# Expert 0's weight split: six pieces between score copies and maxima instead of three at the tiles' ends

## The edit

The three copies and three subtractions become six each, of 128x1024. ScalarE makes piece q in tile q+2 after it has placed the queries, and VectorE subtracts piece q in tile q+2 between the score copies and the maxima. The semaphores count by one a piece.

```diff
 # ScalarE
+            def first_hi(q):
+
+                k, cols = part(q)
+                act.wait_ge(in_w[k], 16)
+                act.copy(w_hi[0][:, k, cols], w_raw[:, k, cols]).then_inc(split_hi, 1)
+
             def attend(t, g, r):
                 u = r % 2
                 if has(t, 0):
                     place_q(t, u)
+                if isinstance(t, int):
+                    first_hi(t - 2)
                 if has(t, 2):
                     for n in range(3):
                         probs(t - 2, u, n)
...
-            def first_hi(k):
-
-                act.wait_ge(in_w[k], 16)
-                act.copy(w_hi[0][:, k, :], w_raw[:, k, :]).then_inc(split_hi, 2)
...
             for t in range(2, 2 * GT):
                 attend(t, t // GT, t % GT)
-                if 2 <= t <= 4:
-                    first_hi(t - 2)
 # VectorE
+            def first_lo(q):
+
+                k, cols = part(q)
+                dve.wait_ge(split_hi, q + 1)
+                dve.tensor_tensor(w_lo[0][:, k, cols], w_raw[:, k, cols], w_hi[0][:, k, cols].bitcast(F32),
+                                  ALU.subtract).then_inc(split_lo, 1)
+
             def attend(t, g, r):
                 u = r % 2
                 if has(t, 0):
                     masked(t, u)
+                if isinstance(t, int) and t > 1:
+                    first_lo(t - 2)
...
-            def first_lo(k):
-                dve.wait_ge(split_hi, 2 * k + 2)
-                dve.tensor_tensor(w_lo[0][:, k, :], w_raw[:, k, :], w_hi[0][:, k, :].bitcast(F32),
-                                  ALU.subtract).then_inc(split_lo, 2)
...
             for t in range(2, 2 * GT):
                 attend(t, t // GT, t % GT)
-                if 5 <= t <= 7:
-                    first_lo(t - 5)
```

## The computation

```python
x = x + tanh(g_xattn) * mha(layernorm(x), ctx, ctx, mask)   # 16 heads of 16, 77 keys
x = x + tanh(g_ffn) * moe(layernorm(x))

def moe(x):                                   # E = 8 experts, I = 1024, K = 2
    logits = x @ gate_w.T
    top_v, top_i = top_k(logits, 2)
    probs = softmax(top_v)
    combine = einsum('tk,tke->et', probs, one_hot(top_i, 8))
    for wg, wu, wd, we in experts:
        hidden = silu(x @ wg.T) * (x @ wu.T)
        out = out + we[:, None] * (hidden @ wd.T)
    return out
```

## Baseline

| | us |
|---|---|
| median of 3 runs | 550.04 (547.04 to 550.37) |
| the profiled execution: time, span | 550.13, 548.5 |
| TensorE busy | 480.8 (88%) |
| VectorE busy | 326.4 (59%) |
| ScalarE busy | 264.1 (48%) |
| GpSimd busy | 209.2 (38%) |

### One profiled run, no edit

The page is one execution under the profiler, slowest core; times in us unless marked ns, Lnnn a source line. Parts: engine busy times, 40 slices in busy tenths (PEclk is TensorE's granted clock), DMA queues, the critical chain, the costliest instruction groups (busy, mean ns, idle before and its releaser), DMA issues.

```text
span 548.5 us, 10825 instructions
## 1 busy us (share of the span) xinstructions
PE 480.8 (88%) x3439; PEld 447.3 (82%) x3440; DVE 326.4 (59%) x813; ACT 264.1 (48%) x583; POOL 209.2 (38%) x207
## 2 busy tenths in 40 slices
PE   1898988899996029999999999999999999999970
PEld 0466877678785029999999999999999999999970
DVE  4794776877766316647647548548548548454440
ACT  3535854556655016437437437447447346343430
POOL 6486665558775722030330330331231231232033
PEclk9999999999999558999999999999999999999995
DMA  8930000017103327623623623523523520220121
GB/s 272 352 92 0 1 1 1 2 59 289 39 30 128 110 71 223 230 22 101 191 23 100 194 23 108 180 29 104 181 39 116 160 44 3 39 44 6 34 23 15
DMA packets 18977, 50.45 MB, mean 92 GB/s; under 512 B 3520, under 2 KB 11584, under 8 KB 15616
## 3 DMA queue, kind: packets, MB, share of 16 engines
q1 hardware_dynamic: 8288, 19.87, 10.9%
q10 hardware_dynamic: 3168, 19.82, 10.6%
q0 software_dynamic: 7488, 10.35, 9.9%
HBM read 33.94 MB, written 16.62 MB: 92 GB/s over the span
## 4 chain that ended last, share of the span: by engine, by line
PE 72%; POOL 9%; DVE 7%; issue 7%; DMA 2%; ACT 2%; DVEq 0%; POOLq 0%; ACTq 0%; SPq 0%
PE ps L1064 38%; PE ps L1074 18%; PE ps L951 4%; POOL xs L485 3%; PE ps L919 2%; PE ps L1087 2%; POOL rstd L494 2%; PE ps L1052 2%; PE ps L871 1%; PE ps L935 1%; POOL p_sb L471 1%; PE ps L830 1%; POOL x_all L517 1%; PE ps L890 1%; DMA x_all<-in_x 1%
## 5 line engine op out<-in xcount | busy, mean ns | idle before, releaser
L1064 PE MATMUL ps<-xt,w_hi 128*128 128x288 f32 x1024 | 200.2, 300 | 0.5 <-DVE xt L1414 0.5
L569 POOL DMA_INDIRECT out<-y,idx x48 | 74.9, 1560 | 247.2 <-DVE y L1466 239.3
L1064 PEld LDWEIGHTS ps<-xt,w_hi 128*128 128x128 f32 x1024 | 157.4, 191 | 0.8 <-issue 0.8
L1074 PE MATMUL ps<-ht,w_hi 128*128 128x288 f32 x512 | 120.1, 295 | 0.8 <-DVE ht L1452 0.8
L1064 PE MATMUL ps<-xt,w_lo 128*128 128x288 f32 x512 | 110.5, 297 | 0.0
L1447 DVE TENSOR_TENSOR hid<-sg,ps 128x288 f32<-128x288 f32 x128 | 57.9, 452 | 71.1 <-ACT sg L743 70.8
L743 ACT ACTIVATE sg<-ps 128x288 f32<-128x288 f32 x128 | 52.8, 412 | 94.4 <-PE ps L1064 94.3
L1074 PEld LDWEIGHTS ps<-ht,w_hi 128*128 128x128 f32 x512 | 88.5, 188 | 1.0 <-DVE ht L1452 1.0
L1064 PEld LDWEIGHTS ps<-xt,w_lo 128*128 128x128 f32 x512 | 83.0, 191 | 0.0
L1452 DVE TENSOR_TENSOR ht<-hid,ht 128x288 fp32r<-128x288 f32 x128 | 58.4, 456 | 39.0 <-ACT ht L747 36.9
L747 ACT CAST ht<-hid 128x288 fp32r<-128x288 f32 x128 | 55.5, 434 | 41.9 <-DVE hid L1447 41.9
(11 more groups left out here) (154 smaller groups left out, 606.8 us busy)
## 6 DMA issues: line engine op xcount, KB each, us to landing
w_raw<-in_wg_t ACTq DMA_DIRECT2D x6, 1024.0 KB, 4.8
w_raw<-in_wu_t ACTq DMA_DIRECT2D x6, 1024.0 KB, 4.9
w_raw<-in_wd_t ACTq DMA_DIRECT2D x6, 1024.0 KB, 5.0
xs_t<-xs SPq DMA_DIRECT2D x17, 297.0 KB, 3.0
xs<-pad_rows SPq DMA_DIRECT2D x12, 297.0 KB, 8.4
x_all<-in_x SPq DMA_DIRECT2D x4, 512.0 KB, 6.9
w_raw<-in_wg_t SPq DMA_DIRECT2D x2, 1024.0 KB, 6.5
w_raw<-in_wu_t SPq DMA_DIRECT2D x2, 1024.0 KB, 8.9
```

The lines of the kernel that those rows point to most:

```text
L569: pool.indirect_dma_start(out_rows, bass.IndirectOffsetOnAxis(ap=idx[0:TC, c:c + 1], axis=0), y[0:TC, c, :], None, bounds_check=NTOK - 1, ...
L1064: mm = pe.matmul(ps[2 * (i % 2) + m][:, 0:TR], lhsT=w[:, m, k * FI + i * P:k * FI + (i + 1) * P], rhs=xt[:, part, k, :], start=(k == 0 and ...
L1074: mm = pe.matmul(ps[4 + c][:, 0:TR], lhsT=w[:, 2, j * D + c * P:j * D + (c + 1) * P], rhs=ht[:, part, j, :], start=(j == 0 and part == 0 a ...
```

## A guess before measuring

Tiles 2 to 7 were taken as bound by a loop through VectorE, then TensorE. Tiles 2 to 8 summed to 58.7 us against 58.45, +0.3 us with the rest only shifted, giving 549.8 us (546.0 to 553.0).

## Timing with the edit

Change in run time: -0.33%.

| | before | after |
|---|---|---|
| median of 20 runs, us | 550.05 (547.04 to 550.94) | 547.62 (546.39 to 548.81) |
| ratio | | 0.9967, 95% interval 0.9953 to 0.9982 |
| span of the profiled execution, us | 548.5 | 546.0 |

Six of the 20 executions of before took 547.0 to 547.7 us, no longer than the median after, and fourteen 549.9 us or more; the profiled one is of the fourteen, so what follows explains those.

What follows compares the result with a forecast made beforehand.

Steps and rivals of the forecast that it cites:

- the hold on rstd lengthens the tiles: At the tiles' ends: during a whole subtraction GpSimd's rstd takes 2.60 us instead of 0.55, so normalisation and values come late.
- The removed loss: Tiles 6 to 8: time above plain tiles owed to three subtractions of 2.28 to 2.55 us, about 5.7 us.
- The plain tile: Attention tile from 108.66 to 116.39: 7.73 us, as 4.23 of VectorE, then 3.50 of TensorE.
- The first tile with a choice of experts: Tile 8: lasts 10.05 us before, against 9.12 for tile 12; counted as 9.1 in the sum.
- The added pieces: Tiles 2 to 7: six pieces of 1.218 us; tile 2 hides its own, the others pay about 1.2 each, 6.0 in all.
- the piece lies inside the loop through VectorE and TensorE: Between score copies and maxima: each piece lengthens the tile's loop, about 1.2 us each in tiles 4 to 7.
- ScalarE's pieces cost nothing: Tiles 2 to 7: ScalarE's pieces fall into its idle time, so no time was added for them.
- the clock's dip: Tiles 6 and 7, 3.3 and 1.4 us above a plain one: 1.4 us of it a clock dip to 0.85.
- pieces between copies and maxima hold nothing up: Between score copies and maxima: GpSimd waits for the maxima there, so a piece holds up nothing; no size given.
- The rival: Attention tiles: TensorE is the limit, pieces mostly hide in VectorE's 2.3 us wait; 544.5 us, over 1% faster at 0.09.

## Review

### Why the time came out where it did, and where the prediction was wrong

The prediction was 549.8 us (546.0 to 553.0), within 1% at 0.86, from a sum of +0.3 us; measured were 547.62 us against 550.05, a ratio of 0.9967 (0.9953 to 0.9982). The range and the class hold; the sum doesn't, since the seven tiles 2 to 8 became 2.45 us shorter (58.45 to 56.00). Its two large terms, a loss of 5.7 us that goes and 6.0 us of pieces that come, were wrong by 1.4 us each, and in the same direction. That the time still lies in the range is owed to the range's width of 7 us.

**The main cause.** A whole subtraction of 2.3 us at a tile's end held up GpSimd's rstd (the variance to the power -1/2, which the normalised rows need), and TensorE stood 1.8 to 1.9 us for the rows that hang on it; behind the first such wait its clock fell (0.58 granted from 79.9 to 84.0 us) and the values took 3.91 us instead of 2.48. With the subtractions halved and put between the score copies and the maxima, TensorE's waits in tiles 4 to 7 are at most 0.96 us and the clock stays at 1.00. Both links were shown by runs: the same whole subtractions at the same ends, made to wait only until rstd was done, shortened the seven tiles from 58.45 to 55.36 us, and the kernel took 547.23 us; and with rstd still held up but TensorE's first two waits filled with unused matmuls, the clock stayed at 1.00 and the tile of the dip fell from 11.03 to 9.81 us. There the filling overran its two waits by 0.51 and 0.58 us, so that the seven tiles fell only to 57.78 us, and the time, 549.09 us, can't be told from that of before.

**That the hold on rstd lengthens the tiles: right.** rstd took 2.60 us beside a whole subtraction and 0.55 without. In before it ended 0.42, 0.40 and 0.40 us behind the three subtractions' ends (75.94 + 2.55 and 76.31 + 2.60 are the first). The Trainium skill, SBUF — State Buffer, section "Who interferes with whom", states that a VectorE instruction with two SBUF inputs contends with a GpSimd instruction that reads SBUF, and that the later one blocks until the earlier is done; the trace of before agrees, by the 2.60 against 0.55 us. With the halves at the tiles' ends it went the other way too: a half of 1.2 us that began while GpSimd's subtraction of the maxima ran took 2.96 us.

**The removed loss, put at 5.7 us: too small.** With no subtraction in these tiles they took 51.35 us, so the three cost 7.10. The step that failed is what a tile is without them. The plain tile was read from tile 9 (7.73 us), where TensorE also has five small matmuls that rank the chosen experts, while tiles 5 to 7 last 7.53. The first tile with a choice of experts, tile 8, was put at 9.1 us from tile 12 and lasts 8.34, so that its loss was 1.71 us and not 0.9; in tile 12, where GpSimd also issues the sending of rows, TensorE waits 0.82 us for the normalised rows even after the change, and in tile 8 it doesn't. Tile 5 was given no loss and had 0.28 us (7.80 against 7.52).

**The added pieces, put at 1.2 us each and 6.0 in all: too large.** They lengthen the tiles by 56.00 - 51.35 = 4.65 us. In tiles 3 and 5 to 7 a piece costs 0.98 us, as it overlaps the copies before it and the maxima behind it; in tile 4 it costs 0.74 (8.51 against 7.77), as TensorE was busy throughout that tile in before (all 7.70 us from 62.90 to 70.60); in tile 2 none, as predicted. That the piece lies inside the loop through VectorE and TensorE was right: a tile is 4.24 us of VectorE and then 3.29 of TensorE without it, and 5.22 and 3.29 with it. That ScalarE's pieces cost nothing was right too: with them in place and no subtraction in the tiles, tiles 2 to 4 lasted 5.57, 7.08 and 7.77 us, as before.

**That the clock's dip was part of the loss: right; that it was the larger part of the gain is an estimate.** It was put at 1.4 us; filling the waits gave 1.22 us in that tile as measured, and about 1.7 of the 2.45 with the overrun taken off (an estimate). The Trainium skill, Perfetto Trace Analysis, section "Matmul Optimizations", advises that matmuls run back to back, as the engine scales its power with its use; the trace agrees, with 1.00 granted where the wait was filled and 0.58 where it was not.

**That pieces between copies and maxima hold nothing up: right of rstd, but the place isn't what gives the gain.** The prediction never priced the place and the halving apart. Whole subtractions moved inside left rstd at 0.55 us, but the 2.28 us in the loop made TensorE wait 2.04 us for the residual, its clock fell behind the first such wait (0.57 from 78 to 82 us), and the kernel took 550.8 us against 550.05 (ratio 1.0027). The halves at the tiles' ends left rstd held up for 1.38 to 1.55 us, with TensorE waiting 0.50 to 0.75 us in tiles 5 to 8 and at most 1.28 in tiles 3 and 4, and took 547.19 us. The halving by itself gives the gain; the place by itself doesn't.

**The rival, that TensorE is the limit and the pieces are mostly hidden (544.5 us): wrong.** With the subtractions behind the attention the tiles are 4.65 us shorter than with the pieces in them, so little of a piece is hidden.

What stays open: whether the dip is in every execution of before, as only one was traced. In 35 further ones the mean granted clock is known: 0.954 to 0.956 in 21, all of 549.4 us or more, and 0.957 to 0.961 in 14, among them all seven below 548 us. The dip takes about 0.003 off that mean (an estimate: 4.1 us at 0.58 in 548.5), so it would fit that some lack it, and against those the change would gain little.

### What to carry to other kernels

Price a side job by the longest wait that it leaves on the bottleneck engine, not by its sum: six pieces of 1.2 us and three of 2.3 are the same work, and the three made TensorE wait some 2 us and run slow behind it, at the tiles' ends as inside them. Where the same three were made to wait for rstd, TensorE's wait was 1.23 us and the clock held. Read the plain duration of a stage from one that has the same instructions on every engine, and look at the granted clock behind each long wait before the difference is put down to the order of the work.

### What was not expected of the hardware

- The clock falls behind some of the long waits only: behind the first of two waits of 2.04 us and not the second in one kernel, behind 1.90 and not 1.83 and 1.80 us in before; where the first two waits were filled, it fell behind the third. No wait up to 1.28 us in these tiles had it.
- The hold between VectorE and GpSimd goes by order: a subtraction of 1.2 us that began 0.45 us behind GpSimd's of the maxima took 2.96 us.
- An fp32 matmul of 128x512 went in as two instructions, and three of them took 2.58 us, not the 1.4 us read from four earlier instructions that took 1.88 us together.
